# Two cross-attention layers with feed-forward and expert layers: new stage orders, and attention outputs of the second layer in four half-used banks per tile

**Trace summary.** The page is one execution under the profiler, slowest core; times in us unless marked ns, Lnnn a source line. Parts: engine busy times, 40 slices in busy tenths (PEclk is TensorE's granted clock), DMA queues, the critical chain, the costliest instruction groups (busy, mean ns, idle before and its releaser), DMA issues.

```text
span 80.5 us, 2062 instructions; the slowest of 8 cores (76.7 to 80.5 us)
## 1 busy us (share of the span) xinstructions
PE 66.3 (82%) x821; PEld 48.4 (60%) x821; DVE 45.0 (56%) x140; ACT 37.4 (46%) x79; POOL 21.5 (27%) x42
## 2 busy tenths in 40 slices
PE   5990999999563981999999999779669598999880
PEld 2261789595512551997996259668437396944460
DVE  0007405499999665033304630599999708287970
ACT  6132132322762599016652476478267524137530
POOL 5005000299966003304002420310220002026700
PEclk9998555999999998589999999999999999999997
DMA  1569942699994000000000000000000000000002
GB/s 31 184 153 313 277 135 36 188 259 218 232 377 169 10 0 0 0 0 8 0 0 4 0 0 0 8 0 4 8 0 0 0 8 0 0 0 0 0 0 65
DMA packets 3144, 5.41 MB, mean 67 GB/s; under 512 B 760, under 2 KB 1760, under 8 KB 3136
## 3 DMA queue, kind: packets, MB, share of 16 engines
q1 hardware_dynamic: 3136, 5.29, 23.1%
HBM read 5.16 MB, written 0.13 MB: 66 GB/s over the span
## 4 chain that ended last, share of the span: by engine, by line
PE 46%; DVE 30%; issue 7%; DMA 5%; ACT 5%; POOL 3%; SPq 1%; DVEq 0%; ACTq 0%; POOLq 0%
PE bank L329 11%; PE bank L246 7%; DMA x_res<-in_x 5%; DVE row_max L730 5%; PE bank L274 5%; PE bank L258 5%; DVE row_sum L740 5%; DVE probs L528 4%; DVE probs L733 4%; PE bank L299 3%; PE bank L339 2%; PE bank L349 2%; PE bank L265 2%; PE bank L361 2%; ACT L540 2%
## 5 line engine op out<-in xcount | busy, mean ns | idle before, releaser
L638 POOL TENSOR_TENSOR ln_rs<-ln_ve,neg_half 128x1 f32<-128x1 f32 x8 | 4.4, 551 | 33.2 <-DVE ln_ve L713 33.2
L329 PE MATMUL bank<-wo_sb,oT 128*128 128x128 f32 x64 | 9.6, 309 | 2.2 <-ACT oT L480 2.2
L329 PEld LDWEIGHTS bank<-wo_sb,oT 128*128 128x128 f32 x64 | 9.0, 222 | 2.9 <-issue 2.7
L246 PE MATMUL bank<-cT,wk_sb 96*128 96x256 f32 x32 | 10.2, 455 | 0.2 <-DMA wk_sb<-in_L_xattn_Wk 0.2
L274 PEld LDWEIGHTS bank<-xnT,wq_sb 128*128 128x128 f32 x64 | 9.1, 222 | 1.2 <-issue 0.8
L274 PE MATMUL bank<-xnT,wq_sb 128*128 128x128 f32 x64 | 9.6, 308 | 0.0
L749 DVE TENSOR_TENSOR x_res<-bank,x_bias 128x128 f32<-128x128 f32 x6 | 1.7, 289 | 12.8 <-PE bank L329 10.0
L258 PE MATMUL bank<-wv_sb,cT 96*64 96x512 f32 x32 | 8.6, 618 | 0.0
L480 ACT ACTIVATE pT<-bank 128x512 f32<-128x512 f32 x8 | 4.7, 596 | 8.1 <-PE bank L299 8.1
L246 PEld LDWEIGHTS bank<-cT,wk_sb 96*128 96x128 f32 x32 | 6.9, 236 | 2.1 <-issue 1.3
L299 PE MATMUL bank<-ident,probs 128*128 128x128 f32 x32 | 4.8, 278 | 4.0 <-POOL probs L528 2.4
(11 more groups left out here) (92 smaller groups left out, 101.8 us busy)
## 6 DMA issues: line engine op xcount, KB each, us to landing
wq_sb<-in_L_xattn_Wq SPq DMA_DIRECT2D x2, 512.0 KB, 8.6
wo_sb<-in_L_xattn_Wo SPq DMA_DIRECT2D x2, 512.0 KB, 11.3
wv_sb<-in_L_xattn_Wv SPq DMA_DIRECT2D x2, 384.0 KB, 10.0
w_in<-in_L_ffn_W SPq DMA_DIRECT2D x2, 256.0 KB, 5.8
we_sb<-in_L_ffn_We SPq DMA_DIRECT2D x1, 512.0 KB, 12.5
wk_sb<-in_L_xattn_Wk SPq DMA_DIRECT2D x2, 192.0 KB, 3.4
wk_sb<-in_L_xattn_Wk SPq DMA_DIRECT2D x1, 384.0 KB, 11.5
x_res<-in_x SPq DMA_DIRECT2D x2, 64.0 KB, 4.2
```

What stands on the lines that cost most here:

```text
L246: last = pe.matmul(dst[:, n * TOKENS:(n + 1) * TOKENS], wk_sb[l][:, j * P:(j + 1) * P], cT[:, :], start=True, stop=True)
L329: last = pe.matmul(dst[:, 0:D], oT[t][:, j, :], wo_sb[l][:, j, :], start=(j == 0), stop=(j == HP - 1))
```

**Timings so far.**

| | us |
|---|---|
| median of 3 runs | 83.96 (83.47 to 83.99) |
| span of the profiled execution, slowest core | 80.5 |
| spans of the 8 cores | 76.7 to 80.5 |
| TensorE busy | 66.3 |
| VectorE busy | 45.0 |
| ScalarE busy | 37.4 |
| GpSimd busy | 21.5 |

**Reference program.**

```python
def attention(x, context, Wq, Wk, Wv, Wo, bo):        # both layers
    q, k, v = heads(x @ Wq), heads(context @ Wk), heads(context @ Wv)
    attn = softmax(einsum('bhqd,bhkd->bhqk', q, k) * 64 ** -0.5, axis=-1)
    return merged(einsum('bhqk,bhkd->bhqd', attn, v)) @ Wo + bo

def ffn0(x, W1, b1, W2, b2):                          # signs(w) in {-1, 0, 1}, threshold 0.5 * mean |w|
    return gelu(x @ signs(W1).T + b1) @ signs(W2).T + b2

def ffn1(x, Wg, bg, We, be):
    gate = softmax(x @ Wg + bg)
    g = (top 2 of gate, others 0); g = g / sum(g)
    return sum over e of g[e] * (We[e] @ x + be[e])

x = x + attention(layernorm(x), ctx, *L0_xattn)
x = x + ffn0(layernorm(x), *L0_ffn)
x = x + attention(layernorm(x), ctx, *L1_xattn)
x = x + ffn1(layernorm(x), *L1_ffn)
```

**Patch.** The kernel is rewritten around the same stages. What it does:

- Banks are no longer taken in rotation: each job names its bank or banks. Both tiles go through each stage close together, tile 1 first.
- Attention outputs of layer 1 go to four banks of 256 columns per tile, one for each half of the heads and each of the two sequences; `mix` of a half of the heads waits for the two copies of that half alone. In layer 0 they stay in two banks of 512 columns.
- In front of both query projections the normed input is only centred, and the inverse root is applied as the scale of the exponent.
- The x load is one transfer issued by ScalarE, the layer-0 key and query weights come in two contiguous halves each, and small vectors are packed into two arrays.
- Values of a tile come from one product of 128 rows for each half of a head pair, in place of two products of 64 rows side by side.
- Signs of both weights take three VectorE operations each and follow the first half of layer 0's softmax; their sums of absolute values move to ScalarE.
- The gate is worked out from the two largest logits alone, with fewer operations; four experts per tile are added up by VectorE and four are scaled by ScalarE and added by TensorE.
- Every engine's written order is new; TensorE's is that of `JOBS` (with a half of some jobs set apart), ScalarE's is left out below, and VectorE's is shown to the signs of W1.
- The filler products inside the list are gone, and the warm-up has 7 in place of 6.

```diff
+    HALVES = ((1, 0), (1, 1))
+    DVE_EXPERTS = (4, 4)
...
+        JOBS = [
+            (("k", 0, 0), (0,)), (("k", 0, 1), (1,)), (("xT", 0, 0), (2,)), (("xT", 0, 1), (3,)),
+            (("k", 0, 3), (4,)), (("q", 0, 1, 0), (5,)), (("q", 0, 0, 0), (6,)), (("k", 0, 2), (7,)),
+            (("s", 0, 1, 0), (0, 3)), (("s", 0, 0, 0), (2, 4)), (("q", 0, 1, 1), (5,)), (("q", 0, 0, 1), (1,)),
+            (("v", 0, 1, 0), (6,)), (("s", 0, 1, 1), (0, 7)), (("s", 0, 0, 1), (3, 5)), (("v", 0, 0, 1), (2,)),
+            (("v", 0, 0, 0), (4,)), (("pT", 0, 1, 0), (1,)), (("k", 1, 3), (6,)), (("v", 0, 1, 1), (0,)),
+            (("pT", 0, 0, 0), (7,)), (("wsum",), (2,)), (("k", 1, 2), (3,)), (("pT", 0, 1, 1), (5,)),
+            (("pT", 0, 0, 1), (0,)), (("o", 0, 1, 0), (1,)), (("o", 0, 1, 1), (6,)), (("o", 0, 0, 0), (2,)),
+            (("o", 0, 0, 1), (4,)), (("mix", 0, 1), (5,)), (("mix", 0, 0), (3,)), (("v", 1, 1, 1), (0,)),
+            (("xT", 1, 1), (7,)), (("k", 1, 0), (1,)), (("up", 1), (6,)), (("xT", 1, 0), (2,)), (("up", 0), (4,)),
+            (("down", 1), (5,)), (("k", 1, 1), (3,)), (("xT", 2, 1), (2,)), (("down", 0), (7,)),
+            (("q", 1, 1, 1), (6,)), (("q", 1, 1, 0), (4,)), (("s", 1, 1, 1), (2, 5)), (("xT", 2, 0), (0,)),
+            (("s", 1, 1, 0), (3, 7)), (("q", 1, 0, 1), (6,)), (("q", 1, 0, 0), (1,)), (("v", 1, 1, 0), (4,)),
+            (("v", 1, 0, 0), (0,)), (("s", 1, 0, 0), (2, 5)), (("pT", 1, 1, 1), (3,)), (("pT", 1, 1, 0), (7,)),
+            (("s", 1, 0, 1), (1, 6)), (("o", 1, 1, 1, 0), (0,)), (("o", 1, 1, 1, 1), (4,)),
+            (("o", 1, 1, 0, 0), (2,)), (("o", 1, 1, 0, 1), (3,)), (("v", 1, 0, 1), (5,)), (("mix", 1, 1), (7,)),
+            (("pT", 1, 0, 0), (0,)), (("pT", 1, 0, 1), (4,)), (("o", 1, 0, 0, 0), (1,)), (("o", 1, 0, 0, 1), (6,)),
+            (("o", 1, 0, 1, 0), (2,)), (("o", 1, 0, 1, 1), (3,)), (("xT", 3, 1), (5,)), (("logit", 1), (0,)),
+            (("mix", 1, 0), (7,)), (("y", 1, 0), (4,)), (("xT", 3, 0), (1,)), (("y", 1, 1), (6,)),
+            (("logit", 0), (5,)), (("y", 0, 1), (2,)), (("gT", 1), (3,)), (("y", 0, 0), (0,)), (("gT", 0), (5,)),
+            (("sum", 1), (7,)), (("sum", 0), (1,)),
+        ]
+        BANK_OF = dict(JOBS)
...
-            sp.dma_start(wk_sb[0][:, half[0]], wk[0][:, half[0]]).then_inc(ld_k[0], 16)
-            for t in range(T):
-                sp.dma_start(x_res[0][:, t, :], x[t]).then_inc(ld_x[t], 16)
-            sp.dma_start(wk_sb[0][:, half[1]], wk[0][:, half[1]]).then_inc(ld_k0_end, 16)
-            sp.dma_start(wq_sb[0][:, :], wq[0]).then_inc(ld_q[0], 16)
-            sp.dma_start(w1_in[:, :], w1).then_inc(ld_w1, 16)
-            sp.dma_start(w2_in[:, :, :], w2).then_inc(ld_w2, 16)
+            for i in range(2):
+                sp.dma_start(wk_sb[0][:, half[i]], wk[0][i]).then_inc(ld_k0[i], 16)
+            for i in range(2):
+                sp.dma_start(wq_sb[0][:, half[i]], wq[0][i]).then_inc(ld_q0[i], 16)
             sp.dma_start(wv_sb[0][:, :], wv[0]).then_inc(ld_v[0], 16)
-            for src, dst in zip((bo[0], b2, bo[1]), res_bias):
-                sp.dma_start(dst[:, :], src.partition_broadcast(P)).then_inc(ld_bias, 16)
-            for src, dst in ((b1, b1_col), (bg.partition_broadcast(P), bg_all), (be, be_sb)):
-                sp.dma_start(dst[:, :], src).then_inc(ld_small, 16)
-            sp.dma_start(wg_sb[:, :], wg).then_inc(ld_small, 16)
+            sp.dma_start(w1_in[:, :], w1).then_inc(ld_w[0], 16)
+            sp.dma_start(w2_in[:, :], w2).then_inc(ld_w[1], 16)
             sp.dma_start(wo_sb[0][:, :, :], wo[0]).then_inc(ld_o[0], 16)
-            sp.dma_start(wk_sb[1][:, :], wk[1]).then_inc(ld_k[1], 16)
+            sp.dma_start(row_sb[:, :], rows.partition_broadcast(P)).then_inc(ld_row, 16)
+            sp.dma_start(col_sb[:, :], cols).then_inc(ld_col, 16)
+            sp.dma_start(be_sb[:, :], be).then_inc(ld_be, 16)
+            sp.dma_start(wk_sb[1][:, :], wk[1]).then_inc(ld_k1, 16)
             sp.dma_start(wv_sb[1][:, :], wv[1]).then_inc(ld_v[1], 16)
-            sp.dma_start(wq_sb[1][:, :], wq[1]).then_inc(ld_q[1], 16)
+            sp.dma_start(wq_sb[1][:, :], wq[1]).then_inc(ld_q1, 16)
             sp.dma_start(wo_sb[1][:, :, :], wo[1]).then_inc(ld_o[1], 16)
             sp.dma_start(we_sb[:, :, :], we).then_inc(ld_e, 16)
...
-            def values(l, b):
-                dst = begin("v", l, b)
-                if b == 0:
+            def values(l, t, p):
+                if new(pe, ld_v[l], 16):
                     pe.wait_ge(ld_v[l], 16)
+                dst = begin("v", l, t, p)
                 w = wv_sb[l][:, :].rearrange("c (j p d) -> c p j d", p=2, d=DH)
-                for p in range(2):
-                    a = p ^ (b % PB)
-                    last = pe.matmul(dst[a * NK:(a + 1) * NK, :].rearrange("k (j d) -> k j d", j=HP),
-                                     cT[:, b * NK:(b + 1) * NK], w[:, p, :, :], start=True, stop=True)
-                finish(last, "v", l, b)
+                if p == 1 and new(pe, cTx_ready, 1):
+                    pe.wait_ge(cTx_ready, 1)
+                own = (cT, cTx)[p][:, t * P:(t + 1) * P]
+                finish(pe.matmul(dst[:, :].rearrange("k (j d) -> k j d", j=HP), own, w[:, p, :, :],
+                                 start=True, stop=True), "v", l, t, p)
...
             def heads_out(l, t, i):
-                if i == 0:
-                    for b in range(PB):
-                        begin("o", l, t, b)
-                    for b in range(PB):
-                        emptied(pe, "v", l, t * PB + b)
                 emptied(pe, "pT", l, t, i)
-                dst = [bank[bank_no("o", l, t, b)] for b in range(PB)]
-                for j in range(i * HALF, (i + 1) * HALF):
+                for p in range(2):
+                    emptied(pe, "v", l, t, p)
+                halves = (l, t) in HALVES
+                first, last_part = (True, True) if halves else (part("o", l, t) == 0, parts["o", l, t] == 2)
+                names = [("o", l, t, i, b) if halves else ("o", l, t, b) for b in range(PB)]
+                if first:
+                    for name in names:
+                        begin(*name)
+                dst = [bank(*name) for name in names]
+                for n in range(HALF):
+                    j = i * HALF + n
+                    column = (n if halves else j) * NQ
                     for b in range(PB):
                         for a in range(2):
                             p, q = a ^ b, b * NQ
-                            last = pe.matmul(dst[b][p * DH:(p + 1) * DH, j * NQ:(j + 1) * NQ],
-                                             v[l][a * NK:(a + 1) * NK, t * PB + b, j, :],
+                            last = pe.matmul(dst[b][p * DH:(p + 1) * DH, column:column + NQ],
+                                             v[l][a * NK:(a + 1) * NK, t, p, j, :],
                                              pT[t][a * NK:(a + 1) * NK, j, q:q + NQ], start=True, stop=True)
-                        if j == HP - 1:
-                            finish(last, "o", l, t, b)
+                        if last_part and n == HALF - 1:
+                            finish(last, *names[b])
             def mix(l, t, i):
-                dst = begin("mix", l, t) if i == 0 else bank[bank_no("mix", l, t)]
-                if i == 0:
+                for b in range(PB):
+                    emptied(pe, *(("o", l, t, i, b) if (l, t) in HALVES else ("o", l, t, b)))
+                if new(pe, ld_o[l], 16):
                     pe.wait_ge(ld_o[l], 16)
-                    for b in range(PB):
-                        emptied(pe, "o", l, t, b)
-                for j in range(i * HALF, (i + 1) * HALF):
-                    last = pe.matmul(dst[:, 0:D], oT[t][:, j, :], wo_sb[l][:, j, :], start=(j == 0), stop=(j == HP - 1))
-                if i == 1:
+                second = part("mix", l, t) == 1
+                dst = bank("mix", l, t) if second else begin("mix", l, t)
+                for n in range(HALF):
+                    j = i * HALF + n
+                    last = pe.matmul(dst[:, 0:D], oT[t][:, j, :], wo_sb[l][:, j, :], start=(not second and n == 0),
+                                     stop=(second and n == HALF - 1))
+                if second:
                     finish(last, "mix", l, t)
...
+        def half_heads_out(engine, l, t, i, b):
+            filled(engine, "o", l, t, i, b)
+            move_out(engine, oT[t][:, i * HALF:(i + 1) * HALF, b * NQ:(b + 1) * NQ],
+                     bank("o", l, t, i, b)[:, 0:HALF * NQ].rearrange("p (j q) -> p j q", j=HALF), "o", l, t, i, b)
...
             def exponent(l, t, i):
...
+                act.activation(half_probs(t, i), half_probs(t, i), ACT.Exp, scale=ln_rs[:, 2 * l, t:t + 1]
+                               ).then_inc(exp_ready[t][i], 1)
...
+            act.dma_start(x_res[0][:, :, :], x).then_inc(ld_x, 16)
...
+            def ternary(i):
+                if new(dve, w_thr_ready, 2):
```

(229 more changed lines are left out.)

793 lines of the change are left out of this document (373 added, 420 removed).

**Effect.** Run time went down by 17.6%.

The changed kernel takes 68.44 us (median of 4 runs, 68.21 to 68.61) against 83.72 before: ratio 0.8235, 95% interval 0.8178 to 0.8293. That is 15.3 us less by the medians and 14.8 by the ratio. The lower end of the predicted range was 74.3. Some executions of a kernel run slower than its others, with a lower granted clock on some cores, and the ratios here leave them out.

The account below looks back on a forecast made before the run. TensorE was taken to bound the kernel, busy 66.3 us of an 80.5 us span. Savings of 2.5 in work, 1.5 start, 1.5 tail and 1 layer 1 made 6.5: span about 74, time 77.5 us, range 74.3 to 80.8.

Parts of the forecast that it names:

- TensorE's work would fall by 2.5 us: Whole kernel: one-piece values save about 1.5 us, dropped fillers and starting sums about 1.5, against 0.5 of added expert sums.
- The products of the values were to save 1.5 us: Values products, 8.6 us: four records take 0.87 us against 1.01, so 16 halves save about 1.5 us.
- The first maximum of the scores would come 4 us sooner: Start: scores reach VectorE at about 14.5 us against 18.93; postponed keys and queries cost 1 to 2 of the 4.
- The idle time of 14 us: TensorE's idle time at the load, in VectorE softmax stretches and in the tail; a new order can win only this.
- The rival: Both tiles in lockstep leave TensorE waiting on each softmax with too little filler: 84.5 to 85 us; slower given 0.03.
- Layer 1 would give 1 us: Layer 1: half-bank copies let mix start earlier and centring skips the root, about 1 us, mostly idle time.
- The tail would give 1.5 us: Tail: transposes set between the expert products, 1.72 us of which stood ahead, and a shorter gate save 1.5 us.
- From the span to the time 3.5 us were added: Whole kernel: a predicted span of about 74 us was given as a time of 77.5 us.
- the root in layer 0's path: Start: centring drops the inverse root, about 1 us, from the path to the queries.

**Why the prediction was right in direction and wrong in size.**

The kernel became faster, as forecast, but by 15.3 us where 6.2 were forecast. The main cause, for the larger half of it (7.6 us), is the written order of the work together with four half-used banks for layer 1's attention outputs; the rewritten pieces give nearly as much (7.1). Two parts of the change can be told apart. The rewritten pieces are the centring, the one-piece values, the three-step signs, the shorter gate, the packed loads and the list without fillers. The orders are what each engine does when: the kernel before sets tile 0 ahead of tile 1 (a stagger), the new one takes both close together. With all pieces kept and the signs late, but the tiles staggered again and layer 1's outputs in two full banks, the kernel took 75.8 us, against 68.44 for the changed one (ratios to the kernel before 0.9148 and 0.8235). So the rest of the new orders, with the tiles close together, and the four banks give 7.6 us, and the pieces with the late signs the other 7.1 of the 14.8 that the ratio stands for. On cores at full clock with equally slow first key products the span fell from 77.5 us to 73.0 and to 66.6, and TensorE's idle time from 13.5 us to 11.7 and to 6.7.

- **TensorE's work would fall by 2.5 us: the sum came out for the pieces, its parts did not.** The pieces alone took the busy time from 64.0 to 61.3 us (2.7), in the new orders it is 59.9, and where the further 1.4 lie was not measured apart. The products of the values were to save 1.5 us. By the forecast's own difference (1.01 against 0.87 us for four records, of which there are eight sets) it would be 1.1, and all of them together were busy for 8.6 us before, 8.4 with the pieces in the old orders and 8.2 in the changed kernel. That the total of 2.5 is near 2.7 is in part luck.
- **The first maximum of the scores would come 4 us sooner, of which 1 to 2 would be kept: this is the step that failed.** It came at 13.61 us, against 17.34 on the core of before at full clock and 18.93 on its slowest, with four key jobs ahead of the first scores where the forecast counted three. The forecast went on that keys and queries put off must be done later, so that most of the gain is lost, and added 1.5 us. But TensorE was not full later: between 18 us and the end of layer 0's last mix it was idle for 5.1 of 21 us. The work put off went into those holes (0.9 us idle of 17.85 after). Layer 0 ended 7.6 us sooner; 2.0 us of that are a layer-1 key job, a transpose and the up products of one tile (0.87, 0.26 and 0.89 us), which the old order had set before that point and the new one sets behind it. With the tiles staggered the step would have been right: there the first maximum already came at 13.84 us, yet layer 0 ended at 36.23, as late as with the signs early and a first maximum at 15.18 (36.22). In the new order, a first maximum put off by 3.9 us (the signs ahead of it, 17.47) put off the end of layer 0 by 3.0. So whether an early start is kept is set by the order behind it.
- **The idle time of 14 us was taken as something of which little could go.** On the core at full clock 7.2 of its 13.5 us were waits for softmax products, copied outputs and copied queries of one tile, while the other tile's work was written behind the wait. With the pieces in the staggered order waits of 4.6 us for probabilities and copied outputs still lead TensorE's list (6.1 before), and with both tiles close together none of these is left on it. The rival, that this leaves TensorE with too little to fill its waits, was the wrong way round: the stagger was what waited, 2.2 us in one place because ScalarE had two exponents of the next tile and a table load written ahead of two copies.
- **Layer 1 would give 1 us: mis-sized.** It gave 2.7 us, and with two full banks put back alone the last mix ended 2.56 us later and the kernel took 71.0 us. TensorE then waited 0.84 us ahead of one mix and 1.3 ahead of the other, for copies of whole banks. The Trainium skill, PSUM — Partial Sum Buffer, section "PSUM bank collisions raise a hardware error", says to guard PSUM by bank and quadrant, not by address. By that rule a copy of half of the heads can't overlap TensorE's products for the other half in one bank; the kernels wait for whole banks accordingly. No run here shows a collision.
- **The clock was taken as it stood.** The slowest core of before had two stretches with a low granted clock (mean 0.60 from 8 to 16 us, 0.63 from 32 to 36 us, where 1.00 is the level of 2.4 GHz and 0.5 that of 1.2), each behind a wait of TensorE (1.9 us for the first normed tile, 2.2 us for the copied outputs). In the second, a mix took 3.44 us that took 2.02 at full clock. That core reached the first maximum 1.6 us and the end of layer 0 3.0 us later than another core that kept the clock; from there on both ran alike, and their spans differ by 3.0 us. After, every core ran at 0.990 or above. The Trainium skill, TensorE: Matmul & The Clock Gate, section "What's actually happening", says that the gate passes half of the pulses (1.2 GHz) or all (2.4 GHz) by how busy TensorE has lately been; by that rule, the trace agrees, since the stretches follow the waits and fell away with them. But fillers that kept the clock up in the kernel before gained nothing (0.998, 0.993 to 1.003), as four of them took 1.71 us on a core that had no wait there, and one core of before that kept the full clock spanned 79.8 us and was the slowest of its run. So 3.0 us is what separates two cores of one execution, and how much of the 14.8 us the clock gives stays open.
- **The tail would give 1.5 us: wrong.** It took 9.89 us before and 9.78 after. Expert products were moved from ahead of the last transpose to behind it, where they and the identity sums still follow one another on TensorE.
- **From the span to the time 3.5 us were added: mis-sized.** That is the median of 83.96 less the span of 80.5. In the profiled execution of the changed kernel the time is 1.8 us above the longest span (68.38 and 66.6), and in every execution of before with both numbers on record 2.0 to 2.1 (82.45 and 80.4, 83.73 and 81.7), so the 3.5 joined two different executions. With 1.8 to 2.1, the predicted span of 74 would have meant about 76 us, still far above 68.44.
- **Centring in place of normalising** was worth 1.0 us by the medians and 1.7 by the ratios: 69.1 to 69.6 us with the inverse root put back ahead of the queries. The forecast counted about 1 us for the root in layer 0's path; the run puts it back in both layers at once.

What stays open is how the 5 us between the share of tiles and banks together (7.6) and that of the four banks (2.5) divide among single moves, and how the 7.1 us divide among the pieces. Of the 14.8 us, 10.9 show in the spans of cores at full clock (77.5 to 66.6); the other 3.9, which the slowest cores gain beyond that, were not traced to a cause. The worth of a move depends on what else is written around it, as the early signs show: 3.0 us in the new orders, nothing at the end of layer 0 in the old ones.

**What to carry to other kernels.**

When the busiest engine is idle for a sixth of the span, list its waits by releaser and ask of each whether other ready work exists anywhere in the program; with two independent tiles it did here. Do not assume that work put off is lost again, and do not assume that it is not: look whether the order behind it has holes that this work can fill. Size a redesign stage by stage on cores at full clock that started alike, and take the step from span to device time from one execution. Waits can cost more than their length where the clock falls behind them, but filling them with idle products bought nothing here. A result that is consumed in halves can be worth separate banks, if banks are free: here 2.5 us of 68.

**What the runs showed that was not expected.**

- The first eight records of key products took 1.99 to 2.55 us on six cores of the changed kernel and 3.78 us on two, in one execution and with a clock listed at 1.00 there. The two slow starters spanned 66.4 and 66.6 us, the others 63.9 to 66.1. So a single core's span is no measure of a change of a microsecond unless the starts agree; the cores at full clock compared above (of before, of the old orders and of after) took 3.75 to 3.78 us. Why a core starts slowly was not found.
- With the signs ahead of the first softmax and the tiles staggered, cores at full clock spanned as much as with the signs late (71.1 to 73.3 and 71.4 to 73.0 us). But three of the four runs with early signs had a core at a mean clock of 0.926 to 0.948 and took 77.5 to 78.6 us, against 75.55 in the fourth and 75.5 to 76.2 in five runs with the signs late.
